# Products of zeros on TensorE at three stage borders of an eight-layer network

**Profile.** How to read it: one execution, slowest core, us unless ns; L and a number is a source line. 1 busy time by engine, 2 the same in 40 slices (tenths; PEclk the granted TensorE clock), 3 DMA queues, 4 the chain that set the end, 5 groups by cost and what they waited for, 6 DMA issues and landing times. The chain is left out here.

```text
span 1663.4 us, 23904 instructions
## 1 busy us (share of the span) xinstructions
PE 1481.2 (89%) x7768; PEld 679.3 (41%) x7768; DVE 1036.2 (62%) x2527; ACT 913.6 (55%) x1706; POOL 495.0 (30%) x429
## 2 busy tenths in 40 slices
PE   7899999899988989879999986899889999878995
PEld 3444444344433333324434442268422222336663
DVE  6677775111117999966667765934368988186653
ACT  6866666524668999641046673012218888533443
POOL 5202111000137998820012221035101221006881
PEclk9999999999999999999999998999879999799998
DMA  6112210300000000010021119111222220242333
GB/s 161 49 30 59 68 30 2 98 0 1 0 5 3 4 5 5 0 48 1 1 51 27 27 35 398 32 17 22 92 81 68 73 68 21 86 150 33 43 42 86
DMA packets 64079, 84.21 MB, mean 51 GB/s; under 512 B 12442, under 2 KB 54992, under 8 KB 61942
## 3 DMA queue, kind: packets, MB, share of 16 engines
q1 hardware_dynamic: 55814, 75.85, 14.9%
q0 software_dynamic: 8144, 6.85, 3.3%
HBM read 54.09 MB, written 24.08 MB: 47 GB/s over the span
## 5 line engine op out<-in xcount | busy, mean ns | idle before, releaser
L697 ACT ACTIVATE a_probs_sb<-a_t_ps 128x512 f32<-128x512 f32 x512 | 286.1, 597 | 102.3 <-PE a_t_ps L545 56.4
L798 DVE CUSTOM_DVE_ANT_0 a_biased<-a_s_ps,a_bias 128x512 f32<-128x512 f32 x256 | 165.2, 686 | 65.9 <-issue 65.7
L541 PE MATMUL a_t_ps<-a_stack 126*128 126x512 bf16 (+1 forms) x512 | 164.1, 394 | 18.0 <-ACT a_probs_sb L697 6.6
L805 DVE TENSOR_REDUCE a_least_sb<-a_s_ps 128x2 f32<-128x1024 f32 x128 | 153.1, 1221 | 24.6 <-PE a_s_ps L522 23.7
L1597 POOL TENSOR_TENSOR s_dbu<-s_du,s_bs 128x1024 f32<-128x1024 f32 x64 | 152.2, 2389 | 26.1 <-DVE s_h L1678 20.1
L522 PE MATMUL a_s_ps<-a_stack 96*128 96x512 bf16 (+1 forms) x512 | 148.8, 393 | 12.2 <-DMA a_stack<-a_stacks 8.2
L1678 DVE TENSOR_TENSOR_SCAN s_h<-s_ps,s_dbu 128x512 f32<-128x512 f32 x128 | 149.0, 1205 | 6.4 <-ACT s_ps L1460 6.4
L559 PE MATMUL a_o_ps<-a_probs_sb,a_vpad 128*16 128x512 f32 x1024 | 132.0, 611 | 0.1
L1209 PE MATMUL s_ps<-s_hc,ident 128*128 128x512 f32 x256 | 120.5, 592 | 1.2 <-DVE s_hc L1685 1.2
L2093 ACT ACTIVATE q_probs_sb<-q_s_ps,q_most_sb 128x512 f32<-128x512 f32 x128 | 86.5, 683 | 48.1 <-DVE q_most_sb L2171 47.2
L1460 ACT ACTIVATE s_ps<-s_delta,s_decay 128x511 f32<-128x511 f32 x128 | 85.8, 686 | 27.5 <-DVE s_h L1678 27.2
(11 more groups left out here) (525 smaller groups left out, 2780.8 us busy)
## 6 DMA issues: line engine op xcount, KB each, us to landing
x_wu<-in_x_wu SPq DMA_DIRECT2D x2, 4096.0 KB, 17.4
a_stacks<-a_p SPq DMA_DIRECT2D x16, 384.0 KB, 3.3
a_stack<-a_stacks SPq DMA_DIRECT2D x32, 192.0 KB, 3.9
a_stack<-a_stacks SPq DMA_DIRECT2D x64, 96.0 KB, 2.3
a_stacks<-a_p SPq DMA_DIRECT2D x16, 256.0 KB, 2.4
q_q<-q_q SPq DMA_DIRECT2D x32, 128.0 KB, 2.3
x_wd<-in_x_wd SPq DMA_DIRECT2D x2, 2048.0 KB, 33.3
c_w<-in_c_w SPq DMA_DIRECT2D x2, 2048.0 KB, 12.7
```

Source lines behind the costliest of these rows:

```text
L541: last = nc.tensor.matmul(out, operand(1, k, pair, e, TURNED_ROWS)[:, t * P:(t + 1) * P], operand(0, k, pair, e, TURNED_ROWS), start=True, ...
L697: nc.scalar.activation(probs[:, y % PROB_RING, e, :], bank("turned", y, e), ACT.Exp, scale=-1.0).then_inc(probs_ready, 1)
L798: nc.vector.tensor_tensor_reduce(out=biased[:, e, :], in0=s_ps[:, 2 * (x % 2) + e, :], in1=bias[:, h, at:at + N], scale=1.0, scalar=3.0e38 ...
L805: nc.vector.tensor_reduce(least[:, k % 2, both], s_ps[:, 2 * (x % 2):2 * (x % 2) + 2, :], axis=AX.X, op=ALU.min).then_inc(least_ready, 1)
```

**Timings so far.**

| what | value |
|---|---|
| median of three runs | 1658.82 us |
| the profiled execution's own time | 1665.16 us |
| its span | 1663.4 us |
| TensorE matmul busy | 1481.2 us, 89% |
| VectorE busy | 1036.2 us, 62% |
| ScalarE busy | 913.6 us, 55% |
| GpSimd busy | 495.0 us, 30% |
| granted TensorE clock, mean of the span | 0.962 |
| granted clock 735 to 738 us and 738 to 741 us | 0.65, 0.79 |
| granted clock 750 to 755 us | 0.50 |
| granted clock 1183 to 1192 us | 0.50 |
| granted clock 1217 to 1220, 1220 to 1225, 1225 to 1230 us | 0.53, 0.50, 0.76 |
| granted clock 1235 to 1240 us | 0.50 |

**Reference program.**

```python
x = _layernorm(x + attention0(x))                # softmax attention with position slopes
x = _layernorm(x + gated_mlp(x))
x = _layernorm(x + state_space(x))               # y = sum over 16 states of h * C, two branches;
                                                 # result x1 * z + x2 * z + skip
x = _layernorm(x + mixture_of_experts(x))        # starts with logits = x @ w_router.T
x = _layernorm(x + query_softmax_attention(x))
# sparse layer: 32 experts, each takes its `cap` best tokens, 16 expert groups
xe = xf[idx]
up = einsum('eci,eji->ecj', xe, w_up);  gate, upv = split(up, 2)
ye = einsum('ecj,eoj->eco', silu(gate) * upv, w_down)
out = zeros((T, C)).at[idx].add(w * ye)          # + the group part of the same tokens
x = _layernorm(x + out)
# second attention: 16 heads of 8 channels
q, k = rope(x @ w_q.T), rope(x @ w_k.T)
att = softmax(q @ k.T / sqrt(8))
x = _layernorm(x + (att @ v) @ w_o.T)
x = _layernorm(x + expert_choice_ffn(x))
```

**Modification.** Three calls of `keep_busy` have other counts or are new, and those in the sparse layer write another tile.

```diff
@@ attend, TensorE, ahead of the steps
             wait(pe, sums_cleared, 1)
-            keep_busy(core, pe, o_ps[:, :], 11 if alibi else 10)
+            keep_busy(core, pe, o_ps[:, :], 11 if alibi else 18)
@@ gated_and_ssm_stage, TensorE, last lines
                 for j, s in steps(k):
                     prepare(j, s)
             add_up(PAIRS - 1)
+            keep_busy(core, pe, ps[:, 4, :], 6)
@@ sparse_experts, TensorE, last lines
             down(UNITS - 1)
             back(G - 1)
-            keep_busy(core, pe, up_ps[2][:, :], 9)
+            keep_busy(core, pe, d_ps[0][:, :], 20)
             for i in range(B):
                 pe.wait_ge(mixed, i + 1)
                 for t in range(CT):
                     last = nc.tensor.transpose(y_ps[i][:, t * P:(t + 1) * P], y[:, 0, i * CT + t, :], core.ident[:, :])
                 last.then_inc(mixed_turned, 1)
+                keep_busy(core, pe, d_ps[0][:, :], 2)
```

**Forecast.** It took the serial path through in-order TensorE as the bound: queued products of zeros delay real work, against clock gains. Net +1.1, +8.6 and -1.0 sum to +8.7 us on 1658.8, giving 1667.5 us, range 1661 to 1674.

**Effect.** The edit cost 0.68% of the run time.

The changed kernel takes 1669.42 us, the median of five runs (1666.17 to 1672.23); the kernel before took 1657.36 us, the median of five (1653.32 to 1661.22). The ratio is 1.0068, with a 95% interval of 1.0048 to 1.0088: slower by 11.3 us, between 8.0 and 14.6.

What follows compares the result with a forecast made beforehand.

Steps and rivals of the forecast that it cites:

- Products of zeros push back whatever stands behind them: All three places: TensorE executes in order, so each product still queued when real work is ready delays it 0.88 us.
- The sparse end: Sparse layer's end: twenty products plus eight more start the layer norm 10.6 us later, full clock returns 2.0, net +8.6.
- The state-space end: State-space layer's end: six products start the layer norm 2.9 us later, full clock returns 1.8, net +1.1.
- a way to a smaller loss: Clock stays full through router's products and attention's first steps, returning two to five us more: 1663 us; no separate chance given.
- The attention: Ahead of first scores: eight more products delay scores 3.5 us, full clock over some ten steps returns 4.5, net -1.0.

Runs made afterwards that it cites:

- the first four experiments: Against the kernel before: sparse place alone, 1665.51 us; only the two other places, 1656.84; sparse twenty, none behind parts, 1661.49; sparse nine, two behind each part, 1659.55.

**Why the prediction came out right, and where it was off.**

The prediction said 1667.5 us, 8.7 slower, and measured were 1669.42 us and 11.3 slower (8.0 to 14.6). The main cause is the one it named: at the end of the sparse layer twenty products of zeros last 17.3 us, while the first part of the results is there after about 10 us, and two more products stand behind each part. With that place changed alone, the kernel was 7.1 us slower (5.0 to 9.3); with the two other places changed and that one left out, its time was 1.0001 of before (0.9982 to 1.0019).

**Products of zeros push back whatever stands behind them, at 0.88 us each.** Right, and 0.87 us each as measured (17.33 us for twenty). In the changed kernel's trace the part that was added up by 1181.00 us was turned at 1188.16, right behind the twentieth product, and VectorE sat idle for 6.42 us in between. So TensorE did not take the ready part ahead of the products issued before it: work that was ready was held back for 7 us by products that nobody reads.

**The sparse end: the next layer norm 10.6 us later, 2.0 us back by the full clock, net +8.6.** The mechanism is right, the sizes were a little off. Measured from the first product of zeros, the norm starts 26.26 us on instead of 16.59, so 9.7 later: a part with its two products takes 2.16 us and not the 2.4 that the sum of the rows gave, as each row here starts some 0.16 us before the one ahead of it ends. The norm then ends 2.3 us sooner after its start, and the net cost from the last turned results to the end of the norm is 35.6 - 28.2 = 7.4 us, the same 35.6 in every kernel that had both edits of this place. Against the kernel with only the two other places changed, where this stretch took 27.3 us, it is 8.3. The two edits do not add up. Twenty products without any behind the parts cost 3.2 us in this stretch (31.4). Two behind each part after only nine cost nothing (28.1), since they largely fill waits for data: the norm starts 2.3 us later and is 2.4 us shorter. Behind twenty no part has to wait for data, and the four pairs add 4.2 us: 6.9 us of products, less the short waits for VectorE's additions and the idle time ahead of the norm that they cover.

**The state-space end: the norm 2.9 us later, 1.8 back, net +1.1.** The later start was right (5.4 us after the last sums instead of 2.4). It started 3.0 us later than before and ended 1.6 us later, 15.3 us behind the last sums against 13.7 as the mean of the five kernels without these products, so the full clock gave 1.4 back and not 1.8: its first two products took 1.95 us and not 1.75. One term was missing from the sum, though the prediction named it as a way to a smaller loss: the clock then no longer falls during the router's small products (0.99 over them in the changed kernel's trace, 0.67 in that of before). They took 3.71 us instead of 4.6 to 5.3, and the stretch behind the norm was 1.2 us shorter (251.5 against 252.7, means of three and five kernels). The net is +0.4 for the predicted +1.1, and in whole times too small to see.

**The attention: scores 3.5 us later, 4.5 us back, net -1.0.** The term that was mis-sized is the gain, put at some ten steps of scores at half clock. The scores started 15.5 us after the first product of zeros instead of 12.4 (means), so 3.2 later by the unrounded means. From the first score to the first turned scores it took 19.0 us in the three kernels with eighteen products and 21.9 in the five with ten, which gives 2.9 back and a net of about +0.2. In the trace of before only five score steps ran at half clock until it rose at 1227 us (it fell once more, 0.52 from 1234 to 1240 us). And with the change the full clock did not hold: in the changed kernel's trace the granted clock is 1.00 from 1227 to 1239 us, then 0.51 from 1239 to 1246, after 7 us in which VectorE was busy all the time and TensorE only 5.41 us. The prediction had said that this part hung on the clock holding while TensorE waits for VectorE. How the clock went with the count of products can be read from the traces: from 2 to 8 us behind the start of the first scores the granted clock is 1.00 in the three traces with eighteen and 0.50 in the five with ten. A busy TensorE alone did not bring the full clock at one other place: there it was busy for 15.17 of 16 us and had 0.50 all the same (the last section has the row).

**Luck, and what stays open.** The three nets came out at 7.4, 0.4 and 0.2 us instead of 8.6, 1.1 and -1.0. That their sum, 8.0, is near the predicted 8.7 is in part luck, as two terms were too high and one too low. With 8.3 for the sparse end the sum is 8.9. Both lie in the lower part of the measured interval (8.0 to 14.6), and its middle is 11.3. With the attention's count back at ten and the two other places as changed the kernel was 7.0 us slower than before. The profiled executions of this kernel and of the changed one, both at their kernels' medians, differ by 5.1 us, of which only 0.5 lies in the whole second attention; 2.8 lies ahead of the last sums of the state-space layer and 3.3 in the sparse layer ahead of its products of zeros, where the programs do not differ, and 1.5 in the other direction in the rest. So these two traces show no cost of the eighteen products further on. Why executions differ in stretches that no edit touches, and whether that alone makes up the 2 to 3 us between the stretches and the 11.3, the runs do not settle.

**What to carry to other kernels.**

Products of zeros that kept TensorE's clock up (1.00 at the start of the layer norm behind the sparse layer instead of 0.50) were free here only up to the arrival of what TensorE waited for. Behind that they delayed the path, the twenty by 7 us for the first part. What they gave back was small: 1.4 to 2.4 us in a layer norm, 1.2 us in the stretch behind one, 2.9 us in the first scores. Size them by the wait in the trace, in product lengths: the wait before the first part held nine and left 1.8 us, and twenty could not fit. When a run of such products is lengthened, those behind it can lose the gaps that made them free (here 0 us after nine, 4.2 us after twenty), so the two are best measured together.

**What the runs showed of the hardware.**

TensorE's clock also falls to half near the end of the second attention, in some of the traces only. In that of before it stands at 0.50 from 1412 to 1428 us and is back at 1.00 from 1430 us on. The answer by stretches for the kernel before, and for the kernel with only the sparse place changed, each from 1412 to 1428 us of its own span:

```profile
1412.00:1428.00 16.00, 15.17 (x58) 2.39 (x54) 0.55 (x2) 9.09 (x18) 0.00 (x0) 0.50 0.00 1
```

```profile
1412.00:1428.00 16.00, 12.73 (x81) 2.91 (x79) 3.13 (x5) 13.56 (x27) 1.40 (x4) 1.00 0.00 1
```

In the first TensorE was busy 15.17 of 16 us and was granted half the clock all the same; its work there is in the main products of 128 rows by 16 columns of weights and of 51 rows. A group of four such products of value sums takes 1.91 us in the timeline of before where it takes 1.05 with only the sparse place changed:

```profile
1414.86 1.91 PE L559 MATMUL a_o_ps<-a_probs_sb,a_vpad 128*16 128x512 f32 x8
```

```profile
1412.98 1.05 PE L559 MATMUL a_o_ps<-a_probs_sb,a_vpad 128*16 128x512 f32 x8
```

Two of the eight traces have this long dip (the other is that of the changed kernel without the state-space products, with 0.50 from 1416 to 1432 us), and their second attention, from the end of the layer norm ahead of it to the end of the one behind it, takes 249.8 and 250.4 us, where four others take 244.1 to 244.8: more than most effects of this change. The last two, of the changed kernel and of the one with the attention's count at ten, take 247.6 and 247.1 and have the half clock in the layer norm at the attention's end instead (0.50 over its first two products, where the kernel with only the sparse place changed has 1.00). The changed kernel, and the kernel with only the sparse place changed:

```profile
1442.96 3.75 PE L121 MATMUL c_ln_ps_centred<-xT,centre 128*128 128x512 f32 x4 [1.11 <-PEq L327]
```

```profile
1440.17 1.95 PE L121 MATMUL c_ln_ps_centred<-xT,centre 128*128 128x512 f32 x4 [1.11 <-PEq L327]
```

A third such place is in the sparse layer, ahead of the products that the change touches. Five traces have about the half clock over these rows (0.52 to 0.56) and need 166.9 us or more for the layer's stretch ahead of its last products of zeros; three have the full one (1.00) and need 163.7 or 163.8. The changed kernel, and the one with the attention's count at ten:

```profile
1097.50 5.32 PE L85 MATMUL x_sums_ps<-ones_row,nothing 128*128 128x512 f32 x6
```

```profile
1095.16 2.82 PE L85 MATMUL x_sums_ps<-ones_row,nothing 128*128 128x512 f32 x6
```

So a TensorE that was busy for 15.17 of 16 us did not get the full clock here, and the same code gets it in one trace and not in another. The same kernel's executions differ by that much, the 26 runs of the kernel before beside the first four experiments from 1653.09 to 1665.47 us, so an effect of 2 us has to be read from its own stretch.
